# First group norm: who subtracts the means of seven of its eight chunks

### Which function is being tuned?

```python
def _L0_conv_ref(A, P1, P3, gamma, beta, ...):
    A1 = jnp.einsum('noi,bint->bont', P1, A)
    A3 = jnp.einsum('noi,bin->bon', P3, A.mean(-1))
    x = jax.nn.relu(A1 + 0.1 * A3[..., None])
    mean, var = x.mean(axis=(0, 2, 3)), x.var(axis=(0, 2, 3))    # shapes cut short
    return (x - mean) * jax.lax.rsqrt(var + BN_EPS) * gamma + beta

x = x + _L0_conv_ref(_gn(x), ...)
x = x + _L1_conv_ref(_gn(x), ...)     # dense layers, a product over H and W
x = x + _L2_conv_ref(_gn(x), ...)     # three-tap conv with row and column sums
x = x + _L3_conv_ref(_gn(x), ...)     # three depthwise convs with gates, then a projection
```

### What does the change do?

One constant: DVE subtracts the means of all eight chunks, POOL of none.

```diff
-OWN_CH = 1
+OWN_CH = 8
```

### What does the profiler show before the change?

How to read it: one execution, slowest core, us unless ns; L and a number is a source line. 1 busy time by engine, 2 the same in 40 slices (tenths; PEclk the granted TensorE clock), 3 DMA queues, 4 the chain that set the end, 5 groups by cost and what they waited for, 6 DMA issues and landing times.

```text
span 1062.3 us, 21730 instructions
## 1 busy us (share of the span) xinstructions
PE 872.5 (82%) x8899; PEld 595.6 (56%) x8899; DVE 736.5 (69%) x949; ACT 482.6 (45%) x594; POOL 275.9 (26%) x198
## 2 busy tenths in 40 slices
PE   0233995187989988998998886999999996999997
PEld 0231443043544444444544455899999995677776
DVE  8999955456676886777777765346666666577776
ACT  1321466386765755565654332222222221555554
POOL 5209802400321222222232220000000000866660
PEclk9996897598999989999999988999999999899999
DMA  9732222222333110101110011133333340011112
GB/s 194 167 40 48 107 99 94 97 108 108 126 122 128 29 24 23 23 23 23 28 41 23 22 32 44 57 119 120 119 119 119 119 149 1 20 60 56 52 59 69
DMA packets 46996, 80.01 MB, mean 75 GB/s; under 512 B 14944, under 2 KB 23264, under 8 KB 45792
## 3 DMA queue, kind: packets, MB, share of 16 engines
q1 hardware_dynamic: 39040, 69.77, 21.0%
q10 hardware_dynamic: 7872, 9.00, 3.8%
HBM read 59.90 MB, written 35.10 MB: 89 GB/s over the span
## 4 chain that ended last, share of the span: by engine, by line
PE 66%; DVE 8%; issue 3%; ACT 3%; POOL 2%; ACTq 0%; DVEq 0%; POOLq 0%
PE ps L1231 63%; PE ps L1577 1%; DVE st L951 1%; PE ps L1569 1%; POOL WK L497 1%; DVE RG L1098 1%; ACT XB L626 1%; ACT WK L632 1%; DVE me L961 1%; DVE WK L1016 1%; PE ps L1304 1%; ACT RG L632 1%; ACTq L698 0%; DVE WK L939 0%; DVE WK L1106 0%
## 5 line engine op out<-in xcount | busy, mean ns | idle before, releaser
L1231 PE MATMUL ps<-WK,RG 64*64 64x224 f32 (+3 forms) x1216 | 244.2, 397 | 22.1 <-DVE RG L880 18.1
L1231 PEld LDWEIGHTS ps<-WK,RG 128*128 128x128 f32 (+1 forms) x1216 | 214.4, 269 | 46.6 <-issue 43.6
L1231 PE MATMUL ps<-WK,WT 64*64 64x512 f32 (+2 forms) x1216 | 188.7, 636 | 15.1 <-DVE WK L1016 6.6
L1231 PE MATMUL ps<-RG,WT 64*64 64x512 f32 (+1 forms) x832 | 140.8, 629 | 20.8 <-POOL TMP L537 14.7
L632 ACT ACTIVATE WK<-ps,BC 128x1024 f32<-128x1024 f32 x96 | 105.7, 1113 | 95.8 <-PE ps L1231 88.3
L742 ACT ACTIVATE WK<-ps 128x1024 f32<-128x1024 f32 x48 | 49.1, 1024 | 164.8 <-PE ps L1231 164.8
L1231 PEld LDWEIGHTS ps<-WK,WT 64*64 64x64 f32 (+1 forms) x1216 | 56.7, 144 | 110.7 <-issue 80.7
L632 ACT ACTIVATE RG<-ps,BC 128x1024 f32<-128x1024 f32 x96 | 105.5, 1113 | 28.9 <-PE ps L1231 25.8
L561 POOL TENSOR_TENSOR RG<-WK,gates 128x512 f32 (+1 forms) x32 | 42.4, 1323 | 247.4 <-ACT WK L750 238.3
L1231 PEld LDWEIGHTS ps<-WK 32*32 32x32 f32 x4096 | 64.1, 145 | 41.4 <-issue 41.2
L1231 PE MATMUL ps<-WK 32*32 32x32 f32 x4096 | 69.6, 226 | 12.7 <-issue 12.5
(11 more groups left out here) (185 smaller groups left out, 1443.6 us busy)
## 6 DMA issues: line engine op xcount, KB each, us to landing
band_rows<-band_tables SPq DMA_DIRECT2D x64, 192.0 KB
band_rows<-band_tables SPq DMA_DIRECT2D x32, 384.0 KB
RG<-band_rows SPq DMA_DIRECT2D x16, 768.0 KB, 4.2
RG<-band_rows SPq DMA_DIRECT2D x8, 1536.0 KB, 6.4
WK<-WK ACTq DMA_DIRECT2D x64, 136.0 KB
XB<-in_x_dram SPq DMA_DIRECT2D x32, 256.0 KB, 8.4
out_dram<-WK SPq DMA_DIRECT2D x64, 128.0 KB, 2.1
band_tables<-WK SPq DMA_DIRECT2D x8, 94.5 KB
```

What stands on the lines that cost most here:

```text
L1231: return nc.tensor.matmul(out, lhsT, rhs, start=start, stop=stop)
```

### What were the times without the change?

| | us |
|---|---|
| median of three runs | 1069.65 |
| the three runs | 1069.65, 1072.01, 1063.14 |
| the profiled execution, device time | 1064.25 |
| its span in the trace | 1062.3 |
| mean granted TensorE clock over the span | 0.938 of full speed |

### What was expected?

The prediction took TensorE's wait for chunk 1, delayed by VectorE standing still for GpSimd, as the bound. Group 0 at 100.98 instead of 108.10 gains 7.12 us; from the mean 1067.3 that gives 1060.2 us, range 1054 to 1068.

### What happened to the run time?

| | before | after |
|---|---|---|
| median of 20 runs, us | 1066.07 | 1059.06 |
| lowest and highest | 1061.01 to 1074.57 | 1049.18 to 1070.22 |
| mean of the 20 | 1066.96 | 1059.63 |
| the profiled execution | 1064.25 | 1057.72 |
| its span | 1062.3 | 1055.9 |

The medians differ by 7.0 us, the means by 7.3 (0.7% each), the two profiled executions by 6.5. The forecast was 1060.2 us with a range of 1054 to 1068, and a gain of 7.12 us. The gain lies within one per cent, as the prediction held likeliest, though the interval of the ratio reaches past that.

A forecast was written before the change was run, and what follows sets the result against it.

The forecast's parts named there:

- within one per cent: Whole kernel: time changes by less than 1%, 10.7 us, either way; chance 0.66, against 0.28 faster and 0.06 slower.
- The bound, and why it was late: First norm: TensorE waits 18.1 us for chunk 1, late because VectorE stands still during GpSimd's subtractions.
- 2.15 us: First subtractions: VectorE's ends 2.15 us after GpSimd's, taken as the time of one VectorE operation alone.
- The rival by which 6.61 us was the subtraction's own price: VectorE's queue, 86 to 175 us: long durations are its own, group 12 24.2 us slower, 1091.5 us; chance 0.05.
- line 837's 3.66: VectorE's subtraction costs what line 837 does, 3.66 us; group 12 0.65 us later, 1068 us; chance 0.07.
- The start: First norm: chunk 1 ready at 100.84 us, group 0 starting at 100.98 in place of 108.10, gain 7.12 us.
- Group 0: TensorE's first group: clock falls at the same place, group 0 stays at 5.48 us, no gain and no loss.
- That the clock does not fall: TensorE's group 0: clock stays up or returns sooner, 2.05 us more, gain 9.2 us, 1058.1 us; chance 0.06.
- Keeping up: Loop of 16 groups: VectorE readies chunks 3 and 7 some 2.2 us before groups 4 and 12 need them.
- Reaching the end: Behind the loop: no transfer holds later stages back, so the 7.12 us should reach the end.
- pairs such as the prediction saw in four executions: Kernel before: the profiled execution and three runs lie in two pairs, the profiled one in the lower.
- The value: Whole kernel: 1060.2 us, from the mean of four executions, 1067.3, less the 7.12 us gain.

The follow-up runs named there:

- the two runs with GpSimd at work for nobody: Changed kernel plus GpSimd writing an unread tile, by seven subtractions or by 18 memsets: 1076.67 us (1.01 of the kernel before) and 1061.44 us (0.9948).
- the half-way values: Kernel before, but VectorE subtracts 2 or 4 of the eight chunks and GpSimd the others: 1073.90 us (ratio 1.0067) and 1068.54 us (1.0028).

### Why was the prediction right, step by step?

**The bound, and why it was late.** Right. TensorE's one wait shrank, and nothing came up in its place. That VectorE's long durations were standing still, worked out from one pair of rows (2.15 us), is shown by the two runs with GpSimd at work for nobody, by the hump of the half-way values, and by the same 2.14 to 2.15 us from the end of GpSimd's instruction to the end of VectorE's in them. The prediction took the 2.15 us for the time of one VectorE operation alone; alone it takes 2.28. The rival by which 6.61 us was the subtraction's own price falls with 2.28 us, and so does the one with line 837's 3.66: the price was the nearest row's. The Trainium skill, page "SBUF — State Buffer", section "Who interferes with whom", states that only a GpSimd instruction that reads SBUF stands against VectorE's second input, and not one that only writes; the traces agree, with 2.28 us beside memsets and up to 6.61 beside subtractions.

**The start.** Forecast 100.98 us, measured 101.78. Two of the sum's terms were off, both by the clock. Its return during the spreading of means and deviations came later than in the kernel before: of the 16 matmuls that spread them, four intervals were 0.85 us or more before, six after (the others are mostly 0.43). Their rows, before and then after, and ScalarE's third copy after (before: the earlier trace rows):

```profile
81.07 8.94 PE L1231 MATMUL ps<-WK,ones 128*128 128x512 f32 x16 [2.13 <-DVE WK L862]
```

```profile
80.83 9.89 PE L1231 MATMUL ps<-WK,ones 128*128 128x512 f32 x16 [2.13 <-DVE WK L862]
89.05 1.02 ACT L598 ACTIVATE WK<-ps 128x1024 f32<-128x1024 f32 x1 [0.69 <-PE ps L1231]
```

The copy came at 89.05 in place of 88.33, so the multiplication waited 2.12 us and started at 90.17, where 1.06 and 89.39 were forecast. That is 0.78 us. In the five other traces that have this wait it is 0.85 to 2.32 us. The forecast took one execution's value for a fixed one.

**Group 0.** Forecast as slow as before, 5.48 us; it took 107.84 - 101.78 = 6.06, another 0.58 us. With these two, 7.12 - 0.78 - 0.58 = 5.76, and the batch norm came 167.68 - 161.94 = 5.74 us sooner: the working closes within 0.02 us. The closing is that of one execution against one. That the clock does not fall was a rival with 9.2 us of gain. It fell, but between 92 and 94 us, some 2.6 us after the last matmul of the spreading, where the prediction expected the place of before (between 94 and 96, some 5 us after); and it was back close to 107 (rows of stretches, columns as above):

```profile
92.00:94.00 2.00, 0.00 (x0) 0.00 (x0) 1.97 (x2) 0.00 (x0) 0.00 (x0) 0.82 0.20 2
...
106.00:107.00 1.00, 1.00 (x3) 0.35 (x2) 0.97 (x2) 0.00 (x0) 0.00 (x0) 0.53 0.19 72
107.00:108.00 1.00, 1.00 (x4) 0.52 (x3) 1.00 (x1) 0.00 (x0) 0.00 (x0) 1.00 0.20 76
```

**Keeping up.** Right: 2.2 us to spare were forecast, 2.8 were there. Chunk 3 came 0.8 us later than forecast, as chunk 1 had, but group 4 came 1.4 us later, because the slow group 0 added 0.58.

**Reaching the end.** Right: 5.74 us at the batch norm, 6.4 in the span. The other 0.7 us lie behind the first gelu of the last block, where the kernel before took 380.0 us and the kernel after 378.9. Over ten profiles, the stretch from the first line 994 to the first gelu took 485.4 to 492.3 us, and that from there to the end 378.9 to 380.6. So in these ten nearly all of the difference outside the first norm arises in the second and third block. That the spread of the runs comes from there too is likely, but not shown: over the 20 runs of the kernel before it is 13.6 us, twice that of the ten profiles, and there are no pairs such as the prediction saw in four executions. What makes that stretch vary stays open. The granted clock was 0.91 in the three slowest of the ten and 0.92 to 0.93 in the others, but which is cause was not tried.

**The value.** Taking the mean of the four known executions as the base was worth it: 20 runs have a mean of 1066.96, and 1059.63 after. The sum against the profiled execution alone would have said 1057.1, that against the median of three 1062.5. That the times moved by 7.0 to 7.3 us, so near the 7.12 forecast, is partly luck: the trace has 5.74 us at the batch norm, 0.24 of them because VectorE's first subtraction began sooner, and the difference of the means is known to some 3 us.

### What carries over to other kernels?

Before an elementwise step is split between VectorE and GpSimd, look for instructions of VectorE with two SBUF inputs in the same stretch: where their durations are uneven (here 2.28, 4.28 and 6.47 us for one form), subtract the end of GpSimd's instruction and see whether the free duration is left. If so, work handed to GpSimd comes back as standing still, and a half-way split can be worse than either end. Where only the first pieces gate the next engine, what counts is when they are ready, not how busy the engines are: here one engine did all eight chunks and was ready 0.4 us sooner than two had been, and the first pair 6.3 us sooner.

### What had not been expected of the hardware

How long TensorE's first group takes once the clock has fallen is not a constant of the kernel. It took 5.48 us in the kernel before, 6.06 and 6.16 in two executions of the changed one, and 5.01 to 6.52 over the eight traces in which the clock fell; without the fall it took 3.53 and 3.43.

The column of the granted clock has to be read with care. In the kernel after, around the spreading, the rows of stretches read (columns as before):

```profile
84.00:86.00 2.00, 2.00 (x3) 0.67 (x2) 2.00 (x3) 1.02 (x1) 0.00 (x0) 1.00 0.19 2
86.00:88.00 2.00, 2.00 (x6) 0.91 (x5) 2.00 (x1) 0.67 (x1) 0.00 (x0) 1.00 0.19 31
```

Both say full clock, but one has three matmuls in 2 us and the other six, of the same form (a start every 0.85 us from 82.67 to 85.23, and every 0.43 us from 86.70 on). The 1.00 of the first row is not a measurement: this trace holds no record of the clock before 86.5 us, and the view shows a stretch without one as full. Where there is a record, it fits the spacing: here the record at full clock begins at 86.5, and in the kernel before the record rises to full at 84.8 us, where the starts change from every 0.85 us (up to 84.61) to every 0.43 (from 85.12 on).
